# Affinities with the centroids as weights in four stripes, copied and turned back

**Profiler page.** One profiled execution on the slowest core, in us unless ns is written; L12 is line 12 of the kernel. 1 busy time (PEld: TensorE's weight loads), 2 busy tenths in 40 slices (PEclk: granted clock), 3 DMA queues, 4 the chain that ended last, 5 costly groups with the idle time before them and its releaser, 6 DMA issues. The chain is left out here.

```text
span 1413.3 us, 44126 instructions
## 1 busy us (share of the span) xinstructions
PE 1364.6 (97%) x18460; PEld 854.4 (60%) x18460; DVE 1060.9 (75%) x1972; ACT 866.4 (61%) x1775; POOL 264.0 (19%) x436
## 2 busy tenths in 40 slices
PE   7999999999999999999999999899987899999998
PEld 4554334445444444444444444788776789999997
DVE  2566899889888898888898870555688576767775
ACT  3445658787778777887777787654565333343332
POOL 4332011102111111021111110000356411111111
PEclk9999999999999999999999999999997599999999
DMA  7785401112211111122300000313524555454441
GB/s 224 203 210 126 93 18 35 46 34 49 48 33 47 47 36 44 33 50 48 95 3 4 4 2 1 119 44 143 193 81 148 203 187 184 183 183 185 166 179 66
DMA packets 77824, 134.08 MB, mean 95 GB/s; under 512 B 12226, under 2 KB 64443, under 8 KB 72252
## 3 DMA queue, kind: packets, MB, share of 16 engines
q1 hardware_dynamic: 59612, 108.84, 25.8%
q10 hardware_dynamic: 14608, 14.00, 3.1%
q0 software_dynamic: 3408, 8.43, 1.7%
HBM read 67.75 MB, written 23.11 MB: 64 GB/s over the span
## 5 line engine op out<-in xcount | busy, mean ns | idle before, releaser
L1800 DVE TENSOR_REDUCE part_max<-pair 128x2 f32<-128x1024 f32 (+2 forms) x576 | 644.3, 1161 | 63.4 <-PE pair L1218 35.7
L1612 ACT ACTIVATE big<-pair 128x512 f32<-128x512 f32 (+1 forms) x1120 | 580.2, 603 | 178.9 <-PE pair L1246 170.2
L1218 PE MATMUL pair<-big 128*32 128x512 bf16 (+3 forms) x5120 | 343.1, 348 | 5.5 <-DVE part_max L1800 5.4
L1246 PE MATMUL pair<-big 128*32 128x512 bf16 (+3 forms) x5120 | 343.6, 349 | 1.8 <-DMA big<-max_t 0.8
L1268 PE MATMUL pair<-big 128*17 128x512 f32 (+3 forms) x2560 | 287.7, 529 | 0.4 <-POOL big L2229 0.3
L1218 PEld LDWEIGHTS pair<-big 128*32 128x32 bf16 x5120 | 129.8, 96 | 187.9 <-DVE part_max L1800 79.8
L1246 PEld LDWEIGHTS pair<-big 128*32 128x32 bf16 x5120 | 123.6, 96 | 150.2 <-ACT big L1612 72.5
L1625 ACT ACTIVATE std<-moments,eps_col 128x1 f32<-128x1 f32 (+1 forms) x110 | 32.5, 295 | 217.8 <-DVE moments L1838 217.7
L1503 PE MATMUL pair<-big,tok 128*128 128x128 f32 x1248 | 147.8, 278 | 4.6 <-DVE big L2113 4.6
L1503 PEld LDWEIGHTS pair<-big,tok 128*128 128x128 f32 x1248 | 147.1, 194 | 7.4 <-DVE big L2113 5.6
L2229 POOL TENSOR_SCALAR_AFFINE_SELECT big<-big 128x512 f32<-128x512 f32 x128 | 80.0, 635 | 363.2 <-ACT big L1612 363.2
(11 more groups left out here) (184 smaller groups left out, 1277.0 us busy)
## 6 DMA issues: line engine op xcount, KB each, us to landing
tok<-big SPq DMA_DIRECT2D x39, 1024.0 KB, 4.6
big<-in_L_ffn_w SPq DMA_DIRECT2D x16, 1024.0 KB, 13.3
big<-split_dram SPq DMA_DIRECT2D x216, 64.0 KB, 2.8
split_dram<-big ACTq DMA_DIRECT2D x32, 384.0 KB, 3.9
big<-split_dram SPq DMA_DIRECT2D x42, 256.0 KB, 4.1
big<-routed_dram SPq DMA_DIRECT2D x39, 129.0 KB, 2.1
tok<-in_L_attn_x SPq DMA_DIRECT2D x8, 512.0 KB, 6.4
big<-in_c_query_rows SPq DMA_DIRECT2D x8, 512.0 KB, 5.7
```

Of the source, the lines that this page charges most:

```text
L1218: mm = pe.matmul(bank[q:q + STRIPE, o:o + w], m.q_op[slot][:, step.qt, h, step.r * P + q:step.r * P + q + STRIPE], m.k_op[slot][:, h, step ...
L1246: mm = pe.matmul(m.bank[step.bank][k:k + STRIPE, n * w:(n + 1) * w], m.k_op[slot][:, h, step.kb * P + k:step.kb * P + k + STRIPE], m.q_op[ ...
L1612: act.activation(m.p_ring[:, step.place, step.heads[0]:step.heads[-1] + 1, step.at:step.at + w], m.bank[step.bank][:, 0:len(step.heads) * ...
L1800: dve.tensor_reduce(m.part_max[(step.u * QT + step.qt) % 2][:, step.r, step.heads[0]:step.heads[0] + n, step.c], banks[:, :, 0:w], X, ALU. ...
```

**Timings so far.**

| | us |
|---|---|
| median of 3 runs | 1416.16 |
| profiled execution, its own time | 1415.08 |
| its span in the trace | 1413.3 |
| TensorE busy in the span | 1364.6 |
| VectorE busy | 1060.9 |
| ScalarE busy | 866.4 |
| GpSimd busy | 264.0 |
| affinity products in the trace, from the first to the last start | 1031.5 to 1110.1 |

**Task.**

```python
x = input_features.reshape(-1, D)                 # 4096 x 256
aff = x @ centroids.T                             # centroids 8 x 256
eid = jnp.argmax(aff, axis=-1)
...
for e in range(E):
    h = jax.nn.relu(xln @ w1[e] + b1[e])
    ffn = ffn + onehot[:, e:e + 1] * (h @ w2[e] + b2[e])
out = x + alpha * ffn
```

**Change tried.** The affinity product is turned around: for each half of the width, 32 columns of one tensor, of which the first eight are centroids and the rest neighbouring values, are the weights, and 128 turned tokens are streamed. The four blocks of a tile write four stripes of 32 partitions of one bank. ScalarE then copies the 128 x 128 result to SBUF (into the space of the old attention masks), TensorE turns it back into the same bank, and `Best` reads 8 of every 32 columns. The planner gets the two new steps and a cost of 550 ns instead of 1600 for the product. The filler matmuls stream the identity twice in place of the masks.

```diff
-        self.run("pe", Affinity(n, g, route), 1600, ready, ("affinity", g), ("use", n))
+        self.run("pe", Affinity(n, g, route), 550, ready, ("affinity", g), ("use", n))
+
+    def affinity_copy_choices(self):
+        g = sum(("affinity copied", g) in self.done for g in range(TILES))
+        if g < TILES:
+            ready = self.at(("affinity", g), *([("affinity turned", g - 1)] if g else []))
+            if ready is not None:
+                yield ready, 0, self.run, ("act", AffinityCopy(g), 330, ready, ("affinity copied", g))
+
+    def affinity_turn_choices(self):
+        g = sum(("affinity turned", g) in self.done for g in range(TILES))
+        if g < TILES:
+            ready, route = self.at(("affinity copied", g)), next(i for i, tiles in enumerate(ROUTES) if g in tiles)
+            if ready is not None:
+                yield ready, 0, self.run, ("pe", AffinityTurn(g, route), 200, ready, ("affinity turned", g))
...
-                     [("affinity", tiles[-1]), ("gram", tiles[-1] // TPB)] + [("hot", r - 1)] * (r > 0)
+                     [("affinity turned", tiles[-1]), ("gram", tiles[-1] // TPB)] + [("hot", r - 1)] * (r > 0)
...
-        self.columns = sb("columns", [P, 2 * N_G + N_F])
-        self.cent_t = sb("cent_t", [P, KC, EXPERTS])
+        self.cent_columns = sb("cent_columns", [P, KC * EXPERTS + 2 * N_G + N_F])
+        self.columns = self.cent_columns[:, KC * EXPERTS:]
+        self.cent_t = self.cent_columns[:, 0:KC * EXPERTS].rearrange("p (c e) -> p c e", c=KC)
...
+        self.affinity_t = self.masks[:, :, :].rearrange("p a n -> p (a n)").bitcast(F32)
...
-        pe.matmul(m.bank[PRODUCT_BANKS[0]][:, 0:2 * P], m.ident_b[:, :], m.masks[:, :, :].rearrange("p a n -> p (a n)"),
+        pe.matmul(m.bank[PRODUCT_BANKS[0]][:, 0:2 * P], m.ident_b[:, :], wide(m.ident_b[:, :], [P, 2, P], 1),
                   start=True, stop=True)
...
-            for r in range(BPT):
-                o = ((step.g - tiles[0]) * BPT + r) * EXPERTS
-                for c in range(KC):
-                    mm = pe.matmul(m.bank[bank][:, o:o + EXPERTS], m.turned_x[slot][:, c, r * P:(r + 1) * P],
-                                   m.cent_t[:, c, :], start=(c == 0), stop=(c == KC - 1))
+            for c in range(KC):
+                for r in range(BPT):
+                    mm = pe.matmul(m.bank[bank][r * STRIPE:(r + 1) * STRIPE, 0:P],
+                                   m.cent_columns[:, c * EXPERTS:c * EXPERTS + STRIPE],
+                                   m.turned_x[slot][:, c, r * P:(r + 1) * P], start=(c == 0), stop=(c == KC - 1),
+                                   skip_group_check=True)
             mm.then_inc(s.turn_used, 1)
+
+        elif isinstance(step, AffinityTurn):
+            pe.wait_ge(s.affinity_copied, step.g + 1)
+            pe.transpose(m.bank[AFFINITY_BANKS[step.route]][:, 0:P], m.affinity_t,
+                         m.ident[:, :]).then_inc(s.affinity_turned, 1)
...
+        elif isinstance(step, AffinityCopy):
+            act.wait_ge(s.turn_used, step.g + 1)
+            if step.g:
+                act.wait_ge(s.affinity_turned, step.g)
+            act.activation(m.affinity_t, m.bank[AFFINITY_BANKS[step.g]][:, 0:P], ACTF.Copy).then_inc(s.affinity_copied, 1)
...
-            affinity = m.bank[AFFINITY_BANKS[i]][:, 0:shape[1] * EXPERTS].rearrange("p (b e) -> p b e", e=EXPERTS)
+            affinity = m.bank[AFFINITY_BANKS[i]][:, 0:P].rearrange("p (b e) -> p b e", e=STRIPE)[:, :, 0:EXPERTS]
...
-            dve.wait_ge(s.turn_used, tiles[-1] + 1)
+            dve.wait_ge(s.affinity_turned, tiles[-1] + 1)
```

More of the change, by code:

```diff
@@ L545 @@
 Affinity = namedtuple("Affinity", "n g route")
+AffinityCopy = namedtuple("AffinityCopy", "g")
+AffinityTurn = namedtuple("AffinityTurn", "g route")
 Best = namedtuple("Best", "route")
@@ L871, in step @@
         choices = []
-        for engine, sources in (("pe", (self.turn_choices(), self.use_choices())),
-                                ("act", (self.copy_choices(), self.root_choices(), self.end_choices())),
+        for engine, sources in (("pe", (self.turn_choices(), self.use_choices(), self.affinity_turn_choices())),
+                                ("act", (self.copy_choices(), self.root_choices(), self.end_choices(),
+                                         self.affinity_copy_choices())),
                                 ("dve", (self.add_choices(), self.norm_choices(), self.shift_choices(),
@@ L1091, in __init__ @@
         self.turned, self.turn_copied, self.turn_used = sem("turned"), sem("turn_copied"), sem("turn_used")
+        self.affinity_copied, self.affinity_turned = sem("affinity_copied"), sem("affinity_turned")
         self.product, self.added = sem("product"), sem("added")
@@ L1334, in tensor_back @@
         elif isinstance(step, Affinity):
-            slot, tiles = step.n % 2, ROUTES[step.route]
+            slot = step.n % 2
             pe.wait_ge(s.turn_copied, 2 * step.n + 2)
```

**After the run.** Run time stayed within half a per cent, down by 0.42%.

| | before | after |
|---|---|---|
| median, us (6 runs each) | 1416.1 | 1409.24 |
| lowest to highest, us | 1415.08 to 1416.73 | 1407.86 to 1410.55 |
| ratio (95% interval) | | 0.9958 (0.9945 to 0.9971) |
| profiled execution, its own time | 1415.08 | 1410.25 |
| its span | 1413.3 | 1408.5 |

The profiled execution of before was the fastest of its six, that of after the second slowest, so the two traces differ by 4.8 us where the medians differ by 6.9.

A forecast was written before the change was run, and what follows sets the result against it. It took the bound as the engine-to-engine path of about 80 us before the expert tiles, where an affinity product is waited for last; 1.6 us there plus 1.5 to 2 from three earlier products gave 3.3 less, 1412.9 us, range 1408.5 to 1417.5.

The forecast's parts named there:

- Four stripes overlap: Affinity product: stripes of 32 columns run four at a time, so it takes about 0.45 us at full, 0.9 at half clock.
- Copy, turn and handovers: After each affinity product: a 0.28 us copy, a transpose of about 0.25 and two handovers of 0.2 to 0.3 add about 1.1 us.
- The clock stays at half and the last product saves 1.6 us net: Last affinity product at half clock: 3.58 us becomes 0.9, saving 2.7, less 1.1 us added, net 1.6 us.
- side branch: Last tiles: if the full rate of columns kept the clock up, products and turns would halve, giving 1408 us.
- the 3.3 forecast: Whole kernel: 1.6 us at the last product plus 1.5 to 2 us from the three before, 3.3 us less in sum.
- The new order would cost: Slower case: new order of steps delays the scatter and half clock comes earlier, costing 6 us against 3.3 gained: 1419 us.
- What starts earlier ends earlier: Expert tiles after the last product: they keep TensorE nearly full, so an earlier start should give an earlier end.

**Why the prediction was right in direction and half the size.**

The main cause, from the runs: VectorE no longer waits for the affinity products of the last tiles. From the early choice of expert tiles to the last sum of choices it took 11.10 us before, with waits of 1.16 and 2.85 us for the product, and 6.43 us after, with none. Two things took these waits away, and each does most of it alone. One is TensorE's clock, at 1.00 instead of 0.50 through the last tiles: the unchanged kernel with nothing but 128 columns streamed in each affinity product instead of 8, as long as before and in the old order, took 1411.0 us against 1415.25 (ratio 0.9969, 0.9954 to 0.9984). That is 4.2 us of the 6 to 7 measured. The other is the shorter product in its new order of steps: without the planned fillers, and so with the clock mostly at half, the changed kernel took 1410.7 us, 4.6 us less than before.

- **Four stripes overlap: right in kind, too large in size.** I took four at a time from attention's score products, which also run in stripes, and forecast 0.45 us at full and 0.9 us at half clock. It was 0.64 and 1.08 us, against 1.85 and 3.58 before. The Trainium skill, "TensorEngine Tiling (Array Packing)", section "When to Use Tiling", names this swap of the two operands for a narrow streamed operand, and tiles it four times where that operand is 32 wide. By that the product would take a quarter, an estimate from its factor; the trace shows about a third (0.64 of 1.85). The row of the score products does not give four either: their single durations sum to 5.2 times their busy time, but those of the hidden products, which use no stripes, sum to 2.3 times theirs (1248 x 278 ns in 147.8 us). That is the row of the kernel before:

```profile
L1503 PE MATMUL pair<-big,tok 128*128 128x128 f32 x1248 | 147.8, 278 | 4.6 <-DVE big L2113 4.6
```

- **Copy, turn and handovers cost 1.1 us on the path: right at half clock, off the path at full.** At the last tile of the changed kernel they took 0.73 us, from the product's end at 1101.09 to the turn's at 1101.82 us, and VectorE reached the result only at 1102.79. Without the planned fillers, with the clock at 0.50 at that tile, it was 1.01 us from the product's end to VectorE's start, and VectorE waited for the last 0.75 of it. With the product made longer, 1.52 us, copies and turns in place and the clock up, the kernel still took 1410.4 us (ratio 0.9960).
- **The clock stays at half and the last product saves 1.6 us net: this step failed.** It took the clock as given and put its return into a side branch, at 1408 us. In the kernel before, TensorE is busy 5.00 of every 5 us from 1090 to 1105 us at 0.50; after, 3.07, 2.85 and 2.46 of 5 us at 1.00. A turn of a tile takes 1.04 instead of 1.95 us there. In the old order, with the old fillers, the columns streamed make this difference: with 128 instead of 8 in the affinity product TensorE was busy 4.53, 3.22 and 4.55 of 5 us at 1.00. In the changed kernel the fillers have a share in it: without the planned ones the clock was 0.50, 0.84 and 0.50 in these three stretches. The Trainium skill, "TensorE: Matmul & The Clock Gate", section "What's actually happening", says that the slow state is the default and that activity releases it. By the busy column of the profile the trace of before does not agree, as its TensorE was busy without a gap at 0.50. Where the clock did stay mostly at half, without the planned fillers, the gain was 4.6 us (ratio 0.9967, 0.9951 to 0.9982) against the 3.3 forecast, which the interval still holds.
- **Product and clock together, the side branch at 1408 us: near the 1409.2 measured, but the two gains do not add up.** Alone they bring 4.2 us (clock, long product) and 4.6 us (short product and new order, clock mostly at half); together it is 6 to 7 us. Behind both stands VectorE. With the clock up and the product long, the stretch from the early choice to the last sum took 6.38 us, without a wait. With the product short and the clock mostly at half it took 7.18 us, 0.75 of it a wait. So VectorE's own work there is about 6.4 us, and a second remedy finds little left to gain. How the rest divides between product and order of steps is open, as no run separates them.
- **The new order would cost: no sign of it.** I feared a delayed scatter. The planner put one wide VectorE product ahead of the layer norm's sums at 1070 us, GpSimd got its input 1.8 us earlier (1071.63 against 1073.44 us), and the third tile's choice began at 1076.13 instead of 1077.94 us. That is read from the two traces; no run made that change alone, so what it is worth is not shown.
- **What starts earlier ends earlier: in part.** In the two traces the last sum of choices came 7.8 us earlier, the first hidden product 7.3, the second 6.9 (1120.18 instead of 1127.05 us), and the end 4.8 us earlier. From the second hidden product to the end it is 286.2 us before, also with only 128 columns streamed, and 288.3 us after. Part of it is seen: TensorE stands for 0.39 and 0.67 us at 1282 and 1326 us, waiting for a VectorE step that itself waits for nothing that the profile shows. Why the changed kernel has these waits, and where the other microsecond goes, is open.

**What to carry to other kernels.**

When a product streams few columns for each load of weights, look at the granted clock and not at the busy share: TensorE can be busy without a gap and run at half speed, and the same product with more columns, no shorter by itself, was worth about as much here (4.2 us) as a shorter one in a new order (4.6 us). Before adding up the gains of two remedies for the same wait, find what stands behind it, here VectorE's three choices; each remedy alone may nearly reach it. When a row is read for overlap, compare it with a row that has no stripes, since single durations overlap there too. And read the mean clock of the runs beside their times, since it can separate runs that the median puts together.

**What was not expected of the hardware.**

- A load of 128 x 128 weights with 8 columns streamed and one with 128 columns take about the same time (a product 1.85 to 1.95 us and 1.95 to 2.05 us at full clock). Yet in the traces the first had the clock at 0.50 from 1087 to 1123 us and the second had it at 1.00 from 1084 to 1110 us. In another execution with 8 columns it came up in part, 0.82 to 0.85 from 1090 to 1105 us.
- With the two halves of the width issued one behind the other on each stripe, a tile's product took 0.67 us, against 0.64 with neighbours always on different stripes.
- The mean clock of one unchanged kernel varied from 0.976 to 0.986 over 31 runs, and its time from 1411.9 us, at 0.986, to 1421.6 us, at 0.978. With 128 columns streamed the mean clock was never below 0.987 in ten runs.
